# Norm weights spread from one row, stores on another queue, an earlier x2 and a last projection in two halves

## What was changed

- The norm weights come in as one row of 256 values instead of a DMA that writes them to all 128 partitions. A matmul with a row of ones spreads them into PSUM, and ScalarE copies them out with the factor sqrt(D), which GpSimd multiplied before.
- SyncE issues all four stores of the second round of kernels, ahead of the loads of x, `own` and `bias`; before, ScalarE issued two of them, and SyncE the other two behind those loads.
- ScalarE evicts `a_t` behind the spreads of tiles 0 and 1 instead of ahead of them.
- `SHORT_SPIN`, the number of filler matmuls behind the first convolution, is 6 instead of 3.
- VectorE writes both parts of `x2t` for the first half ahead of the spreads of tiles 4 and 5.
- `convolve(5)` moves behind the second projection.
- Behind the last `project_out`, the add, the mix, the second add and the store work in two pieces of 256 columns.

```diff
@@ -58,13 +58,14 @@
 DVE_SPREADS = 2, 3
 WHOLE = 3,
 SPIN = 7, 6, 3
-SHORT_SPIN = 3
+SHORT_SPIN = 6
 EARLY = 3
 LATE = 7
 PSIZE, NPP, PAGES = 32, 16, 64
 KEYS = NPP * PSIZE
 KC = KEYS // P
 STEPS = B * HK
+PIECES = (0, 0, L), (1, 0, L // 2), (1, L // 2, L)
 EPS = 1e-6
 SCALE = float(D) ** -0.5
 NEG = -1e30
@@ -181,6 +182,9 @@
     lags, at = scratch(late, at, NL)
     warm, at = scratch(late, at, 1)
     norm_w, at = scratch(late, at, 2, D)
+    one_row, at = scratch(late, at, P)
+    norm_row, at = scratch(late, at, 2 * D)
+    one_row, norm_row = one_row[0:1], norm_row[0:1]
     thr, at = scratch(late, at, 1)
     half_pi, at = scratch(late, at, 1)
     keep, at = scratch(late, at, P)
@@ -200,6 +204,7 @@
     pc = [bank[2][:, 0:3 * P], bank[3][:, 0:P], bank[6][:]]
     p_x1t = [bank[4][:, 0:3 * P], bank[5][:, 0:P], bank[1][:]]
     conv_out = [pc[i][:, P * (g - lo):P * (g - lo + 1)] for i, (lo, hi) in enumerate(CONV_PARTS) for g in range(lo, hi)]
+    p_norm = bank[1][:, 0:2 * D]
     p_at, p_h = bank[6], [bank[7][:, 0:P], bank[6][:, 0:P]]
     pz = [bank[o // 2][:, P * (o % 2):P * (o % 2 + 1)] for o in range(LC)]
 
@@ -220,7 +225,7 @@
     at_turned, at_ready, h_done, h_masked = sem("at_turned"), sem("at_ready"), sem("h_done"), sem("h_masked")
     z_done, bias_in = sem("z_done"), sem("bias_in")
     k_link, pool_link = sem("k_link"), sem("pool_link")
-    parts_ready = sem("parts_ready")
+    parts_ready, one_set, norm_spread, norm_left = sem("parts_ready"), sem("one_set"), sem("norm_spread"), sem("norm_left")
     rope_angle, rope_trig = sem("rope_angle"), sem("rope_trig")
 
     rows_in_dram = lambda g: HP if g in WHOLE else QP
@@ -253,6 +258,7 @@
         sp.dma_start(consts, io["consts"]).then_inc(consts_in, 16)
         sp.dma_start(ints[:], io["ints"]).then_inc(ids_in, 16)
         sp.dma_start(seq[:], seq_src).then_inc(seq_in, 16)
+        sp.dma_start(norm_row, io["norm_w"].rearrange("k d -> (k d)").unsqueeze(0)).then_inc(norm_in, 16)
         sp.dma_start(xr_in_order, io["xr"].rearrange("p (h c b) -> p h c b", h=S, c=LC)).then_inc(xr_in, 16)
         sp.dma_start(m.ident[:], io["ident"]).then_inc(ident_in, 16)
         sp.dma_start(skip[0:2 * LA], io["skip"].rearrange("p (f u n) -> p f u n", f=2, u=2)).then_inc(skip_in, 16)
@@ -263,16 +269,16 @@
         sp.wait_ge(pad_stored, 16)
         for g in range(NG // 2):
             load_toep(sp, g)
+        store_kernels(sp, 1, 0)
+        store_kernels(sp, 1, 1)
         sp.dma_start(x1, io["x"].rearrange("p (g l) -> p g l", g=NG)).then_inc(x_in, 16)
         sp.dma_start(own, io["own"].rearrange("p (b s) -> p b s", b=B)).then_inc(own_in, 16)
         sp.dma_start(bias, bias_src, allow_slow_non_contiguous=True).then_inc(bias_in, 16)
-        store_kernels(sp, 1, 0)
 
         def load_w(n):
             sp.dma_start(m.wqkv[:, n * LC * L:(n + 1) * LC * L], io["wqkv"][W_ORDER[n]]).then_inc(m.w_in[n], 16)
 
         load_w(0)
-        sp.dma_start(norm_w, io["norm_w"].unsqueeze(0).broadcast_to([P, 2, D])).then_inc(norm_in, 16)
         for g in range(NG // 2, TILES - 1):
             load_toep(sp, g)
         load_w(1)
@@ -289,6 +295,7 @@
         ints_of = lambda name: ints_f[:, INT_AT[name]]
         pool.memset(zeros, 0.0).then_inc(zeros_set, 1)
         pool.memset(half_pi, HALF_PI).then_inc(half_pi_set, 1)
+        pool.memset(one_row, 1.0).then_inc(one_set, 1)
 
         pool.memset(xr[:, :, 0:LC - 1], 0.0).then_inc(xr_ready, 1)
 
@@ -355,8 +362,7 @@
         link(copy(m.mix_idx[:], cond))
         link(copy(m.lens[:], ints_of("seq_len")))
 
-        pool.wait_ge(norm_in, 16)
-        link(ts(norm_w, norm_w, float(D) ** 0.5, None, ALU.mult))
+        pool.wait_ge(norm_left, 1)
         pool.wait_ge(rope_trig, 1)
         h = D // 2
         sin, cos, sin_neg = rope_t[:, 0], rope_t[:, 1], rope_r[:, 0]
@@ -416,11 +422,12 @@
         store_kernels(act, 0, 1)
         waves(1)
         copy = lambda o, i: act.activation(o, i, ACT.Copy)
-        store_kernels(act, 1, 1)
+        act.wait_ge(norm_spread, 1)
+        act.activation(norm_w.rearrange("p k d -> p (k d)"), p_norm, ACT.Copy, scale=float(D) ** 0.5).then_inc(norm_left, 1)
+        for g in range(2):
+            spread_kernels(act, copy, g)
         act.wait_ge(at_turned, 1)
         act.activation(a_t.rearrange("p c n -> p (c n)"), p_at[:], ACT.Copy).then_inc(at_ready, 1)
-        for g in range(2):
-            spread_kernels(act, copy, g)
         leave_x1t(act, copy, 0)
         leave_x1t(act, copy, 1)
         act.wait_ge(rope_angle, 1)
@@ -545,9 +552,8 @@
         mask_h(0)
         dve.wait_ge(bias_in, 16)
         for i in range(2):
-            spread_half(dve, 4 + i)
             leave_x2(0, i)
-        for g in range(6, NG):
+        for g in range(4, NG):
             spread_half(dve, g)
 
         def second_half(step):
@@ -580,6 +586,10 @@
                                          w[rows, f, k, hs].rearrange("p h a -> p (h a)"),
                                          trig[rows, f, k, hs, LA:], start=(k == 0), stop=(k == 1))
             last.then_inc(k_ready, 1)
+        pe.wait_ge(one_set, 1)
+        pe.wait_ge(norm_in, 16)
+        pe.wait_ge(krow_ready, 2)
+        pe.matmul(p_norm, one_row, norm_row, start=True, stop=True).then_inc(norm_spread, 1)
         pe.wait_ge(ident_in, 16)
         pe.wait_ge(rows_in, 32)
         for c in range(LC):
@@ -617,6 +627,8 @@
 
         def linear(k):
             pe.wait_ge(wb_ready, LC)
+            if k == 0:
+                pe.wait_ge(norm_left, 1)
             for o in range(LC):
                 for c in range(LC):
                     pe.matmul(pz[o], wb[:, c, P * o:P * (o + 1)], x1t[:, k, c].rearrange("p b q -> p (b q)"),
@@ -643,9 +655,11 @@
 
             if step == 0:
                 convolve(4)
+            elif step == 1:
                 convolve(5)
-            elif step < 3:
-                convolve(5 + step)
+                convolve(6)
+            elif step == 2:
+                convolve(7)
             elif step == 3:
                 turn_x1(2)
             else:
@@ -709,7 +723,7 @@
     pX = [bank[i] for i in (5, 7)]
     p_rows = [bank[i] for i in (0, 1)]
     table = [nc.gpsimd.alloc_register(f"page{i}") for i in range(NPP)]
-    pW, pM = [bank[i] for i in (6, 0)], [bank[i] for i in (3, 2)]
+    pW, pM = [bank[i] for i in (6, 0)], [bank[i] for i in (3, 2, 4)]
 
     x2v_ready, proj_done, rotated, summed, squared, rstd_step, rstd_ready = (sem(n) for n in (
         "x2v_ready", "proj_done", "rotated", "summed", "squared", "rstd_step", "rstd_ready"))
@@ -762,10 +776,10 @@
             if g == WO_EARLY:
                 sp.wait_ge(v_in[(B - 1) % 2], 16 * KC * (B // 2))
             sp.dma_start(wo[:, REP * g:REP * (g + 1)], io["wo"][:, REP * g:REP * (g + 1)]).then_inc(wo_in[g], 16)
-        for t in range(NT):
-            sp.wait_ge(out_ready, t + 1)
-            sp.dma_start(io["out"][t], m.x2[:, t]).then_inc(stored, 16)
-        sp.wait_ge(stored, 16 * NT)
+        for n, (t, lo, hi) in enumerate(PIECES):
+            sp.wait_ge(out_ready, n + 1)
+            sp.dma_start(io["out"][t][:, lo:hi], m.x2[:, t, lo:hi]).then_inc(stored, 16)
+        sp.wait_ge(stored, 16 * len(PIECES))
 
     def gpsimd(pool):
         def gather(out, name, idx, done):
@@ -942,11 +956,12 @@
                                  start=(h == 0), stop=(h == HQ - 1))
             last.then_inc(wo_done, 1)
 
-        def mix(t):
+        def mix(n):
+            t, lo, hi = PIECES[n]
             pe.wait_ge(diag_ready, t + 1)
-            pe.wait_ge(added, t + 1)
+            pe.wait_ge(added, n + 1)
             pe.wait_ge(pt_ready, STEPS)
-            pe.matmul(pM[t][:], diag[:, t].rearrange("p b s -> p (b s)"), m.x2[:, t],
+            pe.matmul(pM[n][:, 0:hi - lo], diag[:, t].rearrange("p b s -> p (b s)"), m.x2[:, t, lo:hi],
                       start=True, stop=True).then_inc(mixed, 1)
 
         for u in range(NU):
@@ -982,6 +997,7 @@
         mix(0)
         project_out(1)
         mix(1)
+        mix(2)
 
     def scalar(act):
         def squares(r):
@@ -1119,13 +1135,17 @@
             dve.tensor_copy(q[:, g:g + GH, b].rearrange("p g s h -> p g (s h)"),
                             pO[half % 2][:].rearrange("p (g n) -> p g n", g=GH)).then_inc(ot_ready, 1)
 
-        def add_out(t):
+        def add_out(n):
+            t, lo, hi = PIECES[n]
             dve.wait_ge(wo_done, t + 1)
-            dve.tensor_tensor(m.x2[:, t], pW[t][:], m.x2[:, t], ALU.add).then_inc(added, 1)
-
-        def add_mix(t):
-            dve.wait_ge(mixed, t + 1)
-            dve.tensor_tensor(m.x2[:, t], pM[t][:], m.x2[:, t], ALU.add).then_inc(out_ready, 1)
+            x = m.x2[:, t, lo:hi]
+            dve.tensor_tensor(x, pW[t][:, lo:hi], x, ALU.add).then_inc(added, 1)
+
+        def add_mix(n):
+            t, lo, hi = PIECES[n]
+            dve.wait_ge(mixed, n + 1)
+            x = m.x2[:, t, lo:hi]
```

(3 more changed lines are left out.)

## What the kernel has to compute

```python
x = x + conv(x)       # K[h, l] = 2 Re sum_n Ct[h, n] exp(dtA[h, n] * l); causal long convolution with K
                      # along l (512), plus x * D, masked behind length[b]
x = x + lora(x)       # x @ base_weight.T + bias + (x @ A[id[b]].T) @ B[id[b]].T
x = x + attention(x)  # q, k, v = x @ W.T; q, k = rope(rmsnorm(q or k) * norm_w, pos)
                      # 512 paged cache keys and 32 new ones; 32 heads on 8 key heads; softmax; @ Wo.T
x = x + einsum("bct,bcd->bdt", x, weights[condition[b]])
```

## Baseline

| | us |
|---|---|
| median of 3 runs (377.35, 378.76, 444.2) | 378.76 |
| profiled execution, its own time | 378.14 |
| its span on the slowest core | 376.0 |
| PE busy | 362.6 (96%) |
| DVE busy | 198.0 (53%) |
| ACT busy | 191.4 (51%) |
| POOL busy | 156.8 (42%) |
| issue of the load of x (512 KB) by SP | 17.60 |
| load of xr (512 KB), issue to landing | 5.2 |
| the last `project_out` ends | 370.90 |
| issue of the last store | 373.58 |

### Its profile

The page is one execution under the profiler, slowest core; times in us unless marked ns, Lnnn a source line. Parts: engine busy times, 40 slices in busy tenths (PEclk is TensorE's granted clock), DMA queues, the critical chain, the costliest instruction groups (busy, mean ns, idle before and its releaser), DMA issues.

```text
span 376.0 us, 6249 instructions; the slowest of 8 cores (371.7 to 376.0 us)
## 1 busy us (share of the span) xinstructions
PE 362.6 (96%) x2110; PEld 244.3 (65%) x2110; DVE 198.0 (53%) x572; ACT 191.4 (51%) x547; POOL 156.8 (42%) x270
## 2 busy tenths in 40 slices
PE   8878799999999999999999999999999999999995
PEld 3347457444544444777777777777777787777773
DVE  5872664445545516677676667677676661002001
ACT  5141576488879745656666565656666661000000
POOL 6797746366755251864461717364460000000000
PEclk9999999999999999999999999999999999999999
DMA  7698928799998051246023150605159693000000
GB/s 136 181 252 211 304 83 226 268 241 337 314 303 304 9 171 55 67 159 190 35 81 146 40 186 2 224 3 183 42 169 285 224 308 136 0 0 28 2 0 28
DMA packets 21913, 55.73 MB, mean 148 GB/s; under 512 B 3225, under 2 KB 12250, under 8 KB 19322
## 3 DMA queue, kind: packets, MB, share of 16 engines
q1 hardware_dynamic: 15818, 35.85, 32.1%
q0 software_dynamic: 5600, 19.43, 15.8%
q10 hardware_dynamic: 464, 0.06, 0.1%
HBM read 54.73 MB, written 0.61 MB: 147 GB/s over the span
## 4 chain that ended last, share of the span: by engine, by line
PE 60%; DVE 1%; issue 0%; ACT 0%
PE bank L927 15%; PE bank L941 15%; PE bank L903 14%; PE bank L912 8%; PE bank L929 4%; PE bank L913 2%; PE bank L883 1%; PE bank L949 1%; PE bank L891 0%; ACT sm_t L1024 0%; DVE sm_t L1101 0%; DVE x L1128 0%; DVE new_v L1081 0%; DVE sm_t L1113 0%; DVE rope L1089 0%
## 5 line engine op out<-in xcount | busy, mean ns | idle before, releaser
L857 PE MATMUL bank<-wqkv,keys 128*128 128x512 f32 x160 | 72.4, 595 | 2.0 <-DVE keys L533 2.0
L1024 ACT ACTIVATE sm_t<-sm_t,nm_t 128x544 f32<-128x544 f32 x64 | 47.8, 748 | 40.2 <-DVE nm_t L1106 39.9
L927 PE MATMUL bank<-pt_t,wqkv 128*128 128x128 f32 x512 | 67.7, 275 | 0.0
L790 POOL COPY keys<-wqkv 128x256 f32 x112 | 43.1, 434 | 56.5 <-issue 56.5
L903 PE MATMUL bank<-keys,q 128*128 128x512 f32 x128 | 66.2, 600 | 0.0
L1032 ACT ACTIVATE pt_t<-bank 128x512 f32<-128x512 f32 x64 | 37.7, 589 | 50.9 <-PE bank L913 50.7
L927 PEld LDWEIGHTS bank<-pt_t,wqkv 128*128 128x128 f32 x512 | 62.2, 192 | 0.8
L941 PE MATMUL bank<-wqkv,q 128*128 128x512 f32 x128 | 55.6, 595 | 0.0
L912 PEld LDWEIGHTS bank<-ident,sm_t 128*128 128x128 f32 x256 | 31.8, 141 | 34.2 <-issue 31.3
L941 PEld LDWEIGHTS bank<-wqkv,q 128*128 128x128 f32 x128 | 39.3, 309 | 15.7 <-DVE q L1119 0.8
L857 PEld LDWEIGHTS bank<-wqkv,keys 128*128 128x128 f32 x160 | 28.7, 190 | 31.5 <-issue 30.8
(11 more groups left out here) (156 smaller groups left out, 469.6 us busy)
## 6 DMA issues: line engine op xcount, KB each, us to landing
wqkv<-in_wqkv SPq DMA_DIRECT2D x12, 1024.0 KB, 15.8
wqkv<-in_k_pages SPq DMA_DIRECT2D x8, 1024.0 KB, 16.2
wqkv<-in_wo SPq DMA_DIRECT2D x8, 1024.0 KB, 12.5
q<-kpad SPq DMA_DIRECT2D x4, 304.0 KB, 6.1
wqkv<-in_wb_t SPq DMA_DIRECT2D x1, 1024.0 KB, 9.1
wqkv<-kpad SPq DMA_DIRECT2D x3, 304.0 KB, 9.1
wqkv<-kpad SPq DMA_DIRECT2D x1, 576.0 KB, 9.2
keys<-in_xr SPq DMA_DIRECT2D x1, 512.0 KB, 5.2
```

The lines of the kernel that those rows point to most:

```text
L790: last = pool.tensor_copy(stage[:, b % K_RING, i:i + 1], cache[:, bass.ds(page, 1)])
L857: last = pe.matmul(pJ[u % len(pJ)].rearrange("p g d -> p (g d)"), x[:, c], weights[:, n % W_RING, c], start=(c == 0), stop=(c == LC - 1))
L927: pe.matmul(out, vg[:, b % 2, c, D * g:D * (g + 1)], pt[:, j, P * c:P * (c + 1)], start=(c == 0), stop=False)
L1024: act.activation(sm[:, i % 3], sm[:, i % 3], ACT.Exp, bias=nm[:, i % 3:i % 3 + 1], scale=SCALE, accum_out=den[:, i % 4:i % 4 + 1]).then_in ...
```

## Forecast, written ahead of the run

TensorE was taken as almost never idle from the first projection on, leaving gains only ahead of it and behind the last; 2.0 + 0.9 + 0.6 - 0.5 = 3.0 us off 378.76 gave 375.7 us, between 373.6 and 378.2 us.

## Measured

Slower: a run takes 0.9% more time than it did.

The changed kernel took 381.69 us (median of 8 runs, 379.97 to 383.69), against 379.13 us (8 runs) for the kernel before: a ratio of 1.009, with a 95% interval of 1.0061 to 1.0119. It is slower by nearly one per cent.

A forecast was written before the change was run, and what follows sets the result against it.

The forecast's parts named there:

- the end of the front: Ahead of the first projection (39.62 us): TensorE waits 2.02 us for VectorE's x2 half and 2.63 us for ScalarE's copy.
- once x2 is ready TensorE goes on: From the first projection on: TensorE is almost never idle, so gains lie only ahead of it and behind the last one.
- four terms: x2 wait 2.0, earlier first convolution 0.9, tail 0.6, less 0.5 for a gap at the fifth convolution: 3.0 us off.
- The wait of 2.02 us for x2: At the first projection: with VectorE writing x2 first, nearly all of this wait should go, counted as 2.0 us.
- The first convolution was to start 2.0 us earlier: At ScalarE's copy: stores on SyncE and a_t moved behind start the first convolution about 2.0 us earlier.
- the longer spin: After the first convolution: the spin grows from 0.94 to about 1.9 us, leaving about 0.9 us of gain.
- The tail should give 0.6 us: Behind the last projection: two halves overlap mix and add, saving half the 0.69 us add and a little mix.
- A gap of 0.5 us at the fifth convolution: At the fifth convolution: the fourth spread now waits for x2, which may open a gap of about 0.5 us.
- The strongest way to end slower: x, issued about 6 us later, takes much longer than 5.2 us, holds up fourth-tile sums, idles TensorE: about 380 us.

## Looking back

### Why the prediction was wrong

The prediction was 375.7 us, in a range of 373.6 to 378.2 us; the changed kernel took 381.69 us, 0.9% slower than before.

The main cause is the new order on SyncE's queue. The stores of the second round of convolution kernels now stand ahead of x, own, bias and the first weights, and the stores cannot be issued before those kernels are computed (21.7 us on the slowest core). With these three loads put back ahead of the stores, and all the rest of the change kept, the kernel took 375.63 us (0.9956 of before, 0.9919 to 0.9993). With the stores' move as the only change to the kernel before, it took 384.24 us (1.0152 of before, 1.0087 to 1.0216).

How it costs time, as the traces show it: SyncE issued nothing from 17.8 to 21.7 us, and x 5.9 us later. The DMA engines had the first Toeplitz tiles to move until 24.7 to 27.3 us, so they did not stop at once, but behind those the queue ran thin: from 24 to 30 us they moved 150 to 263 GB/s a core instead of 247 to 323. The weights, behind x in the same queue, then shared the engines with the Toeplitz loads of the second half. These wait for the stores to land; before, with the stores behind x, they were issued 6.2 to 8.3 us after the first weights, when those were nearly in, and now 0.6 to 3.5 us after them. A packet of 8192 bytes took 505 ns instead of 325. The second weights landed at up to 48.3 us instead of 43.0. The slowest core waited 1.86 and 4.25 us for weights, and lost 1.49 us more in a projection that began at half clock (5.19 us instead of 3.70). The Trainium skill, "DMA: Bandwidth & Descriptors", section "Queues, rings and completion order", says that on each DMA engine descriptors are consumed in ring order, though a later one may finish its write before an earlier one. By that a load issued behind a late one does not start ahead of it on any engine, while the landing need not keep the order; in this trace the landing kept it too, as these loads of SyncE's queue landed in the order of issue (37.9, 39.6, 41.2 and 48.3 us for first weights, two Toeplitz tiles and second weights on the slowest core).

How the parts weigh is not settled. With x, own and bias ahead of the stores again, but x issued only when those kernels were computed, the kernel took 1.0029 of the time before (0.9988 to 1.007), so by the ratios the late issue makes up about half of the loss; but the weights met the Toeplitz loads there too. With the Toeplitz loads held until the first weights were in, the first weights needed 6.8 to 8.3 us from issue to landing instead of 8.4 to 12.0, so sharing the engines does slow them; yet the time only came down to 1.0072, as the added wait left the engines idle and made the next Toeplitz tile late. And with only the bias, 512 pieces of 4 bytes, taken from its place ahead of the first weights, the kernel took 1.0025 of the time before (1.0005 to 1.0044) instead of 1.009: by the ratios about as large a share as that of the late issue, though x was issued later there too (by up to 25.9 us instead of 24.0); no run gives the reason.

Point by point:

- That the end of the front is set by waits of TensorE that VectorE and ScalarE cause was right for the slowest core of the kernel before. The step that failed is the one behind it: that once x2 is ready TensorE goes on. The sum held four terms, all of compute engines, and none for the loads that the first two projections need, though the diff moves them on their queue. In their place the runs showed waits for weights of 1.86 and 4.25 us on the slowest core, none of which were there before.
- The wait of 2.02 us for x2 was taken as a loss of the kernel. It went away as forecast, but it belonged to one core: in the profile before, the others waited 1.22 us, 0.41 us or nothing there.
- The first convolution was to start 2.0 us earlier, of which 0.9 us should be left after the longer spin. With x ahead of the stores it started 1.4 us earlier on the mean of the cores, and the adapters' first matmul 0.9 us earlier (30.6 instead of 31.5 us). The size is right, but in part by luck: nearly all of it comes from cores 1 and 7, whose convolutions had run partly at half clock before (0.50 to 0.75 from 26 to 30 us). On the other six cores the mean moved by 0.1 us, and core 0, from whose rows the term was read, started that matmul 0.3 us later.
- The tail should give 0.6 us. The last adds ended 2.13 us behind the last projection instead of 2.66, and the span 4.3 us behind it instead of 5.1: 0.5 to 0.8 us. This term held.
- A gap of 0.5 us at the fifth convolution was forecast; it was 0.40 to 1.36 us.
- Those four terms made 375.7 us (378.76 less 3.0), and the kernel with x ahead of the stores took 375.63 us. That the two agree is luck: beside that kernel the kernel before took 377.73 us, a gain of 2.1 us by the medians and of 1.7 us by the ratio, where 3.0 us were forecast.
- The strongest way to end slower was named as x landing late and holding the sums up, because x would take much longer than 5.2 us. It took 4.3 to 6.3 us. x did hold up one core (1.81 us on core 0), but, issued about 6 us later, it landed at 26.7 to 29.6 us, not much later than before (25.3 to 28.6): there it took 8.7 to 11.0 us, as the first Toeplitz loads, issued ahead of it, landed only at 24.0 to 26.7 us. What came late was what stands behind x. The time named with it, about 380 us, was nearer to the measured one than the forecast, but for another reason.

### What to carry to other kernels

A load that is issued long before it is needed may look as if it had time to spare, but it is what fills the queue: moving it behind an instruction that waits for a computation delays every load behind it as well. Here x itself landed 0.8 us later on the mean of the cores, and the second weights up to 10 us later (at 48.3 instead of 38.2 us on one core). Before moving a DMA on a queue, list what stands behind it, with its landing time and the time of its first use, for every core and not only the slowest. When a front is made faster, the same list says which load it runs into next.

### What the runs showed of the hardware

- The same 8192-byte packets took 319 to 325 ns on the mean where the first weights travelled nearly alone, and 501 to 505 ns in two kernels in which loads of 2432-byte packets were issued soon behind them. That is not the whole condition: with the stores' move alone those loads followed the weights by 1.0 to 2.4 us as well, and the packets took 373 ns. The engines count as busy in both cases (share 1.01 to 1.05 on core 3 of the changed kernel from 30 to 48 us, at 177 to 207 GB/s; with x ahead of the stores the same core moved 282 GB/s at a share of 1.03 from 36 to 42 us). A busy share does not tell the rate.
- The bias, 512 pieces of 4 bytes, landed about 0.2 us after the load ahead of it in the two kernels in which all four stores follow it, and up to 3.6 us after it where the first weights do (up to 2.0 us before the change, where two stores follow it). What makes the difference was not tried.
- Equal programs on data of equal size were served unequally: in one execution the second weights landed at 40.2 us on one core and at 48.3 us on another, and other cores were the slow ones in other runs.
